# The first expert product reads its weights where they lie, at an address from a register

**Profile.** How to read it: one execution, slowest core, us unless ns; L and a number is a source line. 1 busy time by engine, 2 the same in 40 slices (tenths; PEclk the granted TensorE clock), 3 DMA queues, 4 the chain that set the end, 5 groups by cost and what they waited for, 6 DMA issues and landing times.

```text
span 341.0 us, 9854 instructions
## 1 busy us (share of the span) xinstructions
PE 295.3 (87%) x3009; PEld 261.8 (77%) x3010; DVE 237.0 (70%) x729; ACT 215.9 (63%) x473; POOL 142.4 (42%) x151
## 2 busy tenths in 40 slices
PE   8949999999999999979315899799989999999940
PEld 6736979787878787877205799799989999989930
DVE  3241487888788888885785277678786888878830
ACT  2302669696969686867521677677867787877620
POOL 4010040363737272727464023555464545464451
PEclk9976999999999999999858799999999999999995
DMA  7990023437362726160133113433433343343331
GB/s 187 333 338 25 0 70 125 154 94 233 78 246 54 271 47 230 44 234 25 47 105 108 48 23 43 68 49 59 58 58 50 54 63 53 58 59 63 46 36 12
DMA packets 25131, 33.62 MB, mean 99 GB/s; under 512 B 3088, under 2 KB 22324, under 8 KB 24084
## 3 DMA queue, kind: packets, MB, share of 16 engines
q1 hardware_dynamic: 17380, 25.93, 25.0%
q0 software_dynamic: 7152, 7.02, 13.5%
q10 hardware_dynamic: 576, 0.40, 0.4%
HBM read 23.16 MB, written 10.17 MB: 98 GB/s over the span
## 4 chain that ended last, share of the span: by engine, by line
PE 48%; DMA 22%; DVE 13%; issue 8%; ACT 3%; POOLq 2%; POOL 1%; DVEq 1%; SPq 0%; ACTq 0%
DMA out<-o_sb,early 17%; PE ps L1020 10%; PE ps L1021 10%; PE ps L1234 6%; PE ps L1117 3%; PE ps L1164 3%; PE ps L1244 3%; DMA early<-xrows 3%; PE ps L1184 2%; PE ps L1198 2%; PE ps L1185 2%; DVE raw L992 1%; PE ps L1093 1%; PE ps L1027 1%; PE ps L1138 1%
## 5 line engine op out<-in xcount | busy, mean ns | idle before, releaser
L545 POOL DMA_INDIRECT out<-o_sb,early x39 | 69.0, 1769 | 83.1 <-DVE o_sb L995 47.4
L1234 PE MATMUL ps<-xt_sb,raw 128*128 128x128 f16 x1170 | 73.3, 221 | 0.3 <-ACT xt_sb L555 0.3
L1001 DVE SCALAR_TENSOR_TENSOR raw<-raw,g_sc 128x512 f16<-128x512 f32 x78 | 44.9, 616 | 35.7 <-ACT raw L684 35.7
L1234 PEld LDWEIGHTS ps<-xt_sb,raw 128*128 128x128 f16 x1170 | 68.1, 99 | 0.6 <-ACT xt_sb L555 0.5
L1244 PE MATMUL ps<-w_hi,raw 128*128 x468 | 61.9, 247 | 1.7 <-DVE raw L1001 1.7
L679 ACT ACTIVATE raw<-ps,inv_fc 128x512 f32<-128x512 f32 x78 | 41.1, 577 | 30.3 <-PE ps L1234 30.3
L1244 PE MATMUL ps<-w_lo,raw 128*128 x234 | 57.6, 246 | 0.0
L684 ACT ACTIVATE raw<-raw,g_sc 128x512 f16<-128x512 f32 x78 | 43.5, 611 | 0.0
L1244 PEld LDWEIGHTS ps<-w_hi,raw 128*128 128x128 f16 x468 | 38.5, 98 | 4.4 <-issue 2.6
L523 POOL DMA_INDIRECT xrows<-pay,dst x32 | 34.3, 1072 | 15.1 <-issue 12.6
L579 ACT ACTIVATE w_hi<-raw,w_sc 128x768 f32 (+3 forms) x32 | 31.8, 1006 | 8.0 <-DVE w_sc L747 8.0
(11 more groups left out here) (196 smaller groups left out, 576.9 us busy)
## 6 DMA issues: line engine op xcount, KB each, us to landing
raw<-w_ffn SPq DMA_DIRECT2D x8, 1344.0 KB, 6.9
early<-xrows SPq DMA_DIRECT2D x39, 97.0 KB, 2.0
raw<-w_ffn SPq DMA_DIRECT2D x8, 384.0 KB, 3.9
xcm<-x_cm SPq DMA_DIRECT2D x8, 192.0 KB, 4.0
xtm<-x_tm SPq DMA_DIRECT2D x8, 192.0 KB, 3.9
out<-t SPq DMA_DIRECT2D x8, 192.0 KB, 2.0
xrows<-padb SPq DMA_DIRECT2D x11, 97.0 KB, 10.2
bpr_s<-b_pr SPq DMA_DIRECT2D x1, 768.0 KB, 10.4
```

What stands on the lines that cost most here:

```text
L545: g.indirect_dma_start(out, bass.IndirectOffsetOnAxis(xg[:, t.u, COL_DST:COL_DST + 1].bitcast(I32), 0), o_sb[:, t.u, :], None, compute_op= ...
L1001: v.scalar_tensor_tensor(g_lo[:, fc.g, a:b, :], g_sb[:, fc.g, a:b, :], g_sc[:, bass.ds(e_fc, 1)], g_hi[:, fc.g, a:b, :], ALU.mult, ALU.sub ...
L1234: last = mm(bank(B_FC[fc.g][h], P, b - a, P)[:, f - a, :], w[:, fc.g, at + f * P:at + (f + 1) * P], xt_sb[:, fc.g, x, :], start=i == 0, st ...
```

**Old kernel.**

| what | us |
|---|---|
| time, median of 3 | 343.5 |
| time of the profiled execution / its span | 342.74 / 341.0 |
| TensorE products busy (share of the span) | 295.3 (87%) |
| VectorE busy | 237.0 (70%) |
| ScalarE busy | 215.9 (63%) |
| GpSimd busy | 142.4 (42%) |
| 212 to 335 us: TensorE products busy of 123 us, granted clock | 111.71, 0.99 |
| idle before the transposes L1224, ended by the load of token rows | 7.4 |

**Computes.**

```python
logits = x @ Wr + br
probs = jax.nn.softmax(logits, axis=-1)
topk_w, topk_i = jax.lax.top_k(probs, TOPK)          # 2 of 8 experts
topk_w = topk_w / jnp.sum(topk_w, axis=-1, keepdims=True)
for e in range(N_EXPERTS):
    w = jnp.sum(jnp.where(topk_i == e, topk_w, 0.0), axis=-1)
    he = jax.nn.gelu(x @ Wfc[e] + bfc[e], approximate=True) @ Wproj[e] + bproj[e]
    out = out + w[:, None] * he
```

**Modification.** VectorE no longer copies the weights, the buffers and their semaphore are gone, and TensorE works out the expert's number of the tile and reads `w_hi` and `w_lo` at an address from that register. The products, their order and their number are the same. `expert` loads a packed word from a table once for each six tiles or peeled group and takes a tile's number out of it by a division and a remainder.

```diff
@@ buffers
-        fc_hi, fc_lo = (raw[:, i, 2 * F:4 * F].bitcast(F16).rearrange("p (g f) -> p g f", g=2) for i in range(2))
@@ VectorE, tile_step
-                if xt is not None:
-
-                    e_xt = expert(dve, xt, known)
-                    v.tensor_copy(fc_hi[:, xt.g, :], w_hi[:, bass.ds(e_xt, 1), W_B:W_C].rearrange("p e f -> p (e f)"))
-                    v.tensor_copy(fc_lo[:, xt.g, :], w_lo[:, bass.ds(e_xt, 1), W_A - W_LO:W_D - W_LO].rearrange("p e f -> p (e f)")).then_inc(S["fcw_ok"], 1)
@@ TensorE, tile_step
                     pe.wait_ge(S["xt_ev"], 2 * fc.j + 2)
-                    pe.wait_ge(S["fcw_ok"], fc.j + 1)
-                    terms = ((0, fc_hi, W_A - W_B), (1, fc_hi, W_A - W_B), (0, fc_lo, 0), (2, fc_hi, 0), (3, fc_lo, W_C - W_A))
+                    e_fc = expert(pe, fc, known)
+                    terms = ((0, w_hi, W_A), (1, w_hi, W_A), (0, w_lo, W_A - W_LO), (2, w_hi, W_B), (3, w_lo, W_C - W_LO))
                     for h, (a, b) in enumerate(PARTS):
                         for f in range(a, b):
                             for i, (x, w, at) in enumerate(terms):
-                                last = mm(bank(B_FC[fc.g][h], P, b - a, P)[:, f - a, :], w[:, fc.g, at + f * P:at + (f + 1) * P], xt_sb[:, fc.g, x, :],
+                                last = mm(bank(B_FC[fc.g][h], P, b - a, P)[:, f - a, :], w[:, bass.ds(e_fc, 1), at + f * P:at + (f + 1) * P].rearrange("p e f -> p (e f)"), xt_sb[:, fc.g, x, :],
                                           start=i == 0, stop=i == len(terms) - 1)
```

More of the change, by code:

```diff
@@ L77 @@
 cnt_i_ok ne_ok cmp_ok til_ok cumt_ok cum_ok ge_ok jmp_ok ej_ok gj_ok bj_ok tab_ok xra_ok ffn_scales
-xg_in0 xg_in1 xg_in2 xg_in3 xg_in4 xg_in5 pk_ok tab_p_ok xt_mm xt_ev fcw_ok fc_mm gelu_ok ghi_ok gs_ok pr_mm os_ok o_ok scat_c0 scat_c1 same_ok after_ok
+xg_in0 xg_in1 xg_in2 xg_in3 xg_in4 xg_in5 pk_ok tab_p_ok xt_mm xt_ev fc_mm gelu_ok ghi_ok gs_ok pr_mm os_ok o_ok scat_c0 scat_c1 same_ok after_ok
 pace_act pace_dve pace_pool pace_sp
```

**After the run.** The kernel now needs 17.8% more time.

The changed kernel takes 404.5 us (median of 4 runs, 403.46 to 406.63) against 344.12 us of the kernel before in the same session: 60.4 us slower, a ratio of 1.178 with a 95% interval of 1.1727 to 1.1834. The profiled execution's span is 402.5 us against 341.0. The tile stage holds all of it: from the first weight load of the first product to the last one of the second product it takes 189.6 to 390.1, 200.5 us, against 188.4 to 328.1, 139.7 us. The clock is not the cause: from 250 to 290 us TensorE was granted its full clock (1.00) in both kernels.

A forecast was written before the change was run, and what follows sets the result against it. The prediction took TensorE to set the pace in the expert tiles, with the change adding register instructions to its queue. It summed 343.5 + 43 for the tiles - 6 for absorbed idle time = 380 us, range 356 to 402.

The forecast's parts named there:

- the main term: Tile stage: register instructions on TensorE's queue lengthen a tile by 1.1 us to about 4.4, about 43 us over 39 tiles.
- the term for idle time: TensorE's 7.4 us of idle time for token rows should be mostly absorbed: minus 6 us.
- VectorE's copies were off the path: Expert tiles: two copies, 0.60 and 0.57 us a tile, run beside TensorE; removing them shortens nothing it waits for in steady tiles.
- The price was read from the second product: Second product: 12 register instructions for 18 products, 122 to 136 ns apart, taken as the price with one and a half pairs.
- the price of one first-product instruction and the tile it gave: First product: 24 register instructions at 110 to 125 ns, 2.6 to 3.0 us against 1.68; tile about 4.4 us.
- The rival that was named: TensorE's queue issues faster than read: tile stays 3.33 us, VectorE's freed time gives 340 us; chance 0.06 faster by over 1%.

**Why the prediction was wrong.**

The direction was right, and so was the mechanism of the main term; its size and the term for idle time were not: 380 us was forecast with a range of 356 to 402, and 404.5 us came out.

**The main cause.** The first product of a tile is 30 matmuls of 128 columns, the second 18 matmuls of 192. The change puts 24 register instructions a tile on TensorE's queue, one for each new weight address, and each takes about 125 ns there. With 24 instructions that no product uses put ahead of products at constant addresses, the kernel took 396.36 us; with the constant addresses alone it took 341.42 us. The first product went from 1.68 us to 3.16 us a tile, the whole tile from 3.33 to about 4.87 us. That is 1.54 us a tile. The first two of the 39 tiles, where TensorE still ran at its lower clock (granted 0.50 from 190 to 194 us), lost only 0.3 us together; the other 37 at 1.54 us make an estimate of 57 of the 60.4 us measured. Idle times, below, add some 2 us. The 128-column products take 56 ns each, so five of them, 0.28 us, cannot cover four register instructions, 0.50 us.

**VectorE's copies were off the path: right.** The prediction said that taking 1.17 us a tile of copies off VectorE shortens nothing that TensorE waits for. With the copies gone and the addresses constant the tile stayed at 3.32 us, and the whole kernel gained 0.7% (interval 0.3 to 1.2%). What VectorE was freed of is less than said, 0.95 us a tile (37.2 us over 39 tiles), as the records of the two copies overlap.

**The price was read from the second product, whose weights TensorE already read at an address from a register: right in kind.** The kernel before issued 12 register instructions a tile there, 122 to 136 ns apart. Because 192-column products take 83 ns and each address had one and a half of them, 124 ns of work stood beside about as much issuing, and nothing showed in the time.

**The step that failed: the price of one first-product instruction and the tile it gave.** The prediction took the 122 to 136 ns to include the products that hang on an instruction, gave 110 to 125 ns each to the 24, 2.6 to 3.0 us for the first product, and made 4.4 us of the tile. The discount was the error. It was given for the number of products that hang on an instruction, said to be more in the first product, though it is fewer (30 on 24, 1.25 each, against 1.5). And the number does not matter: the starts show 125 ns whether one or two products follow an address. So 24 of them take 3.0 us and with what stands around them 3.16: above the top of that bracket, and within the 2.9 to 3.3 us that 122 to 136 ns would have made. The tile came to 4.87 us instead of 4.4, and the term for the tiles to about 57 us, by that estimate, instead of 43.

**The second step that failed: minus 6 us of absorbed idle time.** The prediction let the slower tiles swallow most of the 7.4 us in which TensorE waits for token rows. That wait did fall, by 3.4 us to 4.0, but TensorE's idle time ahead of the first product grew from 0.3 to 6.1 us. Together that is 2.4 us more and not 6 less. The two steps, 14 and 8 us, are most of the 24.5 us that were missing; the rest was not traced. The rows of the kernel before, for the first product and the transposes:

```profile
L1234 PE MATMUL ps<-xt_sb,raw 128*128 128x128 f16 x1170 | 73.3, 221 | 0.3 <-ACT xt_sb L555 0.3
...
L1224 PE MATMUL ps<-ident_h,early 128*128 128x128 f16 x117 | 13.1, 222 | 7.6 <-DMA early<-xrows 7.4
```

Of the new idle time 5.4 us are put down to ScalarE's copy of the turned tokens. The changed kernel at one such place, TensorE's timeline and then the instructions that fetch the word with the experts' numbers (L313):

```profile
234.29 0.34 PE L1217 MATMUL ps<-ident_h,early 128*128 128x128 f16 x3 [0.27 <-issue]
235.44 0.28 PE L1227 MATMUL ps<-xt_sb,w_hi 128*128 128x128 f16 x2 [0.81 <-ACT xt_sb L553]
```

```profile
L313 PEldq FUSED_REGOPS  x2: 46/102/157, 234.4 to 234.9; - x2
L313 PEldq TENSOR_LOAD <-tab_p x1: 309/309/309, 234.5 to 234.5; - x1
L313 PEldq SEQ_ASSERT  x1: 24/24/24, 235.1 to 235.1; - x1
```

The first product needs the tokens of the tile turned one step earlier, so the copy named here is not what it waits for. From 234.4 to 235.1 the queue fetches the word with the experts' numbers, and only then issues the first product. In the kernel before the same fetch (223.0 to 223.7) came after a whole first product had been issued (its 30 products start at 222.32 and run 1.85 us), and TensorE did not stop:

```profile
222.14 0.33 PE L1224 MATMUL ps<-ident_h,early 128*128 128x128 f16 x3
222.32 1.85 PE L1234 MATMUL ps<-xt_sb,raw 128*128 128x128 f16 x30
224.15 0.34 PE L1244 MATMUL ps<-w_hi,raw 128*128 x2
```

```profile
L315 PEldq FUSED_REGOPS  x2: 46/102/157, 223.0 to 223.5; - x2
L315 PEldq TENSOR_LOAD <-tab_p x1: 311/311/311, 223.1 to 223.1; - x1
L315 PEldq SEQ_ASSERT  x1: 24/24/24, 223.7 to 223.7; - x1
```

Every run that makes the fetch ahead of the first product shows 5.4 to 5.6 us of this wait, six times; those with constant addresses, which make it later, show 0.3 to 0.5. In the run with unused register instructions the loss moves with the fetch: 5.0 us, in six waits, ahead of the second product. So the fetch is no longer hidden because the queue has no lead left at the place where it now stands. That holds also where the tile itself is no slower: with 12 register instructions for the first product the tile is back at 3.33 us, and the same 5.4 us of waits stand. No run moved the fetch alone.

**The rival that was named, that the queue could issue faster than it seemed to, did not hold.** With 12 register instructions a tile for the 30 products of the first product the kernel took 349.39 us, with 24 of them, the change, 404.5 us, and with 30 of them 433.16 us; the last 234 instructions (6 a tile) cost 123 ns each.

The Trainium skill, in "TensorE: Matmul & The Clock Gate", section "Wait — 56ns, not 53.3ns?", says that matmuls and weight loads are issued straight to the engine by hardware decode. The Trainium skill, in "Trainium Architecture — The Big Picture", section "The software stack", adds that some other opcodes go to software handlers, which is why some have surprising latency. The trace agrees in what can be seen: pairs at constant addresses start 55 to 56 ns apart, and one register instruction takes 115 to 125 ns. No run here shows by which way a register instruction goes.

**What to carry to other kernels.**

Count the new addresses per product, not the products, before reading an operand at a run-time address on TensorE: multiply them by the spacing of the register instructions in the trace, and compare with the time that the products between them take. Where that is no more, the addresses hide behind the products, as for the second product here (12 instructions beside 1.49 us of products) and for the first with 12 of them (beside 1.68 us). Where it is more, the stretch goes at the pace of the register instructions. Look also at the words that the queue fetches into registers: a fetch that its lead had hidden comes to light where there is no lead. Products that share an address belong side by side, and copies on an engine off the path can be the cheaper way: 344 us here against 404.5.

**What the runs showed of the hardware.**

- A register instruction's record on TensorE's queue is 46 ns (37 ns in a chain on one register), but it takes 125 ns (115 ns) of that queue; the record alone would have priced the change at 24 x 46 ns = 1.1 us a tile, less than the products it runs beside.
- One or two pairs of weight load and product after an address fit in the same 125 ns.
- Weight loads from a register's address are no slower than those from a constant one: 30 of them with 12 addresses ran in 1.68 us.
- At the lower clock, 1.2 GHz (granted 0.50 from 190 to 194 us), five products of 128 columns take 0.53 us and four register instructions hide behind them: the first tile of the changed kernel took 3.50 us, 3.48 before.
- Fetching a word from a table into a register on TensorE's queue spans 0.7 us from its first to its last instruction, 0.3 us of it the load's record. TensorE stood some 0.8 us for it where the queue had no lead.
- With the copies gone and the addresses constant, 66.0 us of GpSimd's waits over the tile stage are put down to an earlier scatter's DMA, beside 19.1 us for VectorE's rows; in the kernel before it was 34.8 us, beside 47.4. It fits rows that are ready earlier and then wait for the scatters, but was not tried further:

```profile
POOL out L543 <- DMA out<-o_sb,early: 66.0, 32, 2.9
```
